# Expert weights of a mixture-of-experts layer prepared two blocks ahead instead of all at once, and routing one-hots marked on one engine instead of two

### What is the reference?

```python
x = x + 0.5 * ffn(layernorm(x))      # call 0
x = x + attn(layernorm(x))
x = x + 0.5 * ffn(layernorm(x))      # call 1

def ffn(x):                          # E, K = 12 experts, 3 per token; 256 -> 640 -> 256
    probs = softmax(x @ Wr + br)
    top_vals, top_idx = top_k(probs, K)
    ew = softmax(top_vals)
    out = 0
    for e in range(E):
        sel = top_idx == e
        mask = sel.any(axis=-1)
        w_e = sum(where(sel, ew, 0)) / max(sel.sum(), 1)
        h = relu(x @ w1[e] + b1[e]) @ w2[e] + b2[e]
        out = out + mask * (w_e * h)
    pooled = out.mean(axis=1)
    phi = sigmoid(relu(pooled @ Wp1 + bp1) @ Wp2 + bp2)
    return out * (1 - (phi > 0.7) * 0.8)
```

### Which lines change?

- **Preparation beside the blocks.** In call 0 the high and low parts of expert b+2 are made during block b, for the first ten blocks. A block's first layer waits only until expert b has its parts (`first(b, q, prepared)`, `w_lo` 8, 12, 16, ...); block b never needs a later expert, since every expert now gets at least one block (the first of `steps` is -1). The sums of squares of the last experts, and the scales of experts 6 to 11, move behind the first blocks' steps.
- **The bias.** In call 0 ACT multiplies `b2` by `wexp`, expert by expert (`weighted_b2`), instead of POOL; DVE's `weigh` waits for its own expert's. In call 1 it stays on POOL.
- **One-hots.** `OHB` has one half instead of two, in float16: ACT multiplies by the token's number plus one (`token1`), four instructions of 210 columns per group. POOL marks nothing. PE's 48 table matmuls have 70 columns instead of 140.
- **Order of the routing.** The softmax of the picked values goes behind `token`; the matmul that sums `EWS` goes behind the first block's transposes (`expert_weights`). POOL waits for the cleared sums after its first four gathers.

The diff, cut to its core:

```diff
@@ POOL, routing and gathers
-                for g in range(ASSIGN // GROUP):
-                    pool.wait_ge(raw_ready, 4 * f + g + 1)
-                    nc.gpsimd.tensor_tensor(
-                        OHB[:, g * GROUP:(g + 1) * GROUP, NT:2 * NT], OHR[g % 2],
...
-                pool.wait_ge(sums_cleared[f], 16 * LANES * (1, CLEARS)[f])
                 pool.wait_ge(table_ready, f + 1)
                 pool.wait_ge(xn_stored, 64 * (f + 1))
                 for b in range(LAG):
-                    if f == 0 and b == 2:
-                        weigh_b2(0, 0, E)
...
                     gather(f, b)
+                pool.wait_ge(sums_cleared[f], 16 * LANES * (1, CLEARS)[f])
@@ ACT, routing
                 for g in range(ASSIGN // GROUP):
                     act.wait_ge(raw_ready, 4 * f + g + 1)
-                    nc.scalar.activation(OHB[:, g * GROUP:(g + 1) * GROUP, 0:NT], OHR[g % 2], ACT.Identity,
-                                         scale=const("row")).then_inc(rows_marked, 1)
+                    for i in range(GROUP // K):
+                        at = g * (GROUP // K) + i
+                        ins = nc.scalar.activation(OHB[:, at * K:(at + 1) * K, :], OHR[g % 2][:, i * K:(i + 1) * K, :],
+                                                   ACT.Identity, scale=const("token1")[:, at:at + 1])
+                    ins.then_inc(marked, 1)
+                    if f == 0:
+                        square_sum(7 + g // 2, g % 2)
+                if f == 0:
                     act.wait_ge(scaled, 1)
+                    high_parts(0)
+                    for m in range(2):
+                        square_sum(9, m)
+            def weighted_b2(e):
+                nc.scalar.mul(b2w[:, bass.ds(e * D, D)], b2w[:, bass.ds(e * D, D)],
+                              wexp[:, bass.ds(e, 1)]).then_inc(b2w_ready, 1)
@@ ACT, blocks
                 high(0, 0)
+                if f == 0:
+                    high(1, 1)
+                    high_parts(1)
+                    for m in range(2):
+                        square_sum(10, m)
+                    relu(0, 0)
+                    act.wait_ge(b2_in, 16)
+                    act.wait_ge(w_ready, 1)
+                    high(2, 0)
+                    for m in range(2):
+                        square_sum(11, m)
+                    weighted_b2(0)
+                    weighted_b2(1)
+                    high_parts(2)
+                    weighted_b2(2)
+                    relu(1, 1)
+                    high_parts(3)
+                    weighted_b2(3)
+                    act.wait_ge(scaled, 2)
+                    with act.Fori(1, PREP) as j:
+                        for q in range(2):
+                            b = j * 2 + q
...
+                            relu(b, q)
+                            high_parts(j * 2 + (q + 2))
+                            weighted_b2(j * 2 + (q + 2))
@@ PE, blocks
                 transposes(0, 0)
+                expert_weights()
                 transposes(1, 1)
-                if f == 0:
-                    pe.wait_ge(w_lo, 4 + 4 * E)
-                first(0, 0)
+                if f == 0:
+                    first(0, 0, 8)
+                    for b in range(2):
+                        transposes(b + 2, b)
+                        first(b + 1, 1 - b, 4 * b + 12)
+                        if b == 0:
+                            pe.wait_ge(xl_ready, FREE + 3)
+                            norms(1)
+                        second(b, b)
+                        if b == 0:
+                            pe.wait_ge(scaled, 2)
+                    with pe.Fori(1, PREP) as j:
+                        for u in range(2):
+                            transposes(j * 2 + (u + 2), u)
+                            first(j * 2 + (u + 1), 1 - u, j * 8 + (4 * u + 12))
+                            second(j * 2 + u, u)
@@ DVE, blocks
                 low(0, 0)
                 low(1, 1)
+                if f == 0:
+                    low_parts(1)
                 split(0, 0)
                 for u in range(2):
                     low(u + 2, u)
+                    if f == 0 and u == 0:
+                        scales(1)
+                    if f == 0:
+                        low_parts(u + 2)
                     split(u + 1, 1 - u)
-                    if u == 0:
-                        dve.wait_ge(b2w_ready, (1, 3)[f])
+                    if f == 0 or u == 0:
+                        dve.wait_ge(b2w_ready, (u + 1, E + 2)[f])
                     weigh(u, u)
+                    if f == 0 and u == 0:
+                        bias_scales(1)
+                        block_scales(slice(E // 2, E))
+                if f == 0:
+                    with dve.Fori(1, PREP) as j:
+                        for u in range(2):
+                            low(j * 2 + (u + 2), u)
+                            low_parts(j * 2 + (u + 2))
+                            split(j * 2 + (u + 1), 1 - u)
+                            dve.wait_ge(b2w_ready, j * 2 + (u + 1))
+                            weigh(j * 2 + u, u)
@@ DVE, before the blocks
                 routing(f)
-                if f == 0:
-                    low_parts(0, E // 2)
-                    scales(1)
-                    low_parts(E // 2, E)
-                    bias_scales()
                 blocks(f)
```

More of the change, by code:

```diff
@@ L240, in build @@
         EWS = carve(T * E)
-        TOT = carve(E * T)
         INC = carve(E * T)
@@ L565, in build, with norm_sums @@
         TB = bank[6].rearrange("p (k t) -> p k t", k=KC)
+        def norm_sums(half):
+            return bank[6][:, E * half:E * (half + 1)]
         def hidden(q, c):
@@ L774, in routing @@
                     pe.wait_ge(onehot_ready, 4 * f + g + 1)
-                    pe.wait_ge(rows_marked, 4 * f + g + 1)
-                    pe.wait_ge(tiles_marked, 4 * f + g + 1)
+                    pe.wait_ge(marked, 4 * f + g + 1)
                     for a in range(GROUP * g, GROUP * (g + 1)):
-                        ins = matmul(bank[3][:, 0:2 * NT], OHA[:, a, :], OHB[:, a, :], a == 0, a == ASSIGN - 1)
+                        ins = matmul(bank[3][:, 0:NT], OHA[:, a, :], OHB[:, a, :], a == 0, a == ASSIGN - 1)
                 ins.then_inc(table_psum, 1)
-                pe.wait_ge(weight_ready, f + 1)
-                matmul(bank[2][:, 0:T * E], ones[:, :], EWS, True, True).then_inc(counted, 1)
-                if f == 0:
-                    norms(1)
             def blocks(f):
@@ L793, in transposes, with expert_weights, first @@
                     ins.then_inc(transposed, 1)
-                def first(b, q):
+                def expert_weights():
+                    pe.wait_ge(weight_ready, f + 1)
+                    matmul(bank[2][:, 0:T * E], ones[:, :], EWS, True, True).then_inc(counted, 1)
+                def first(b, q, prepared=None):
                     e = pe.value_load(eob[0:1, bass.ds(b, 1)], min_val=0, max_val=E - 1)
+                    if prepared is not None:
+                        pe.wait_ge(w_lo, prepared)
                     pe.wait_ge(xl_ready, FREE + f * NB + b + 1)
@@ L1070, in bias_scales @@
-            def bias_scales():
+                for n, (raw, cut) in enumerate(((W1, w1h), (W2, w2h))):
+                    dve.wait_ge(w_hi, e * 2 + (n + 1))
+                    dve.wait_ge(w_lo, e * 4 + (2 * n + 2))
+                    for piece in range(2):
+                        at = piece * (SLOT // 2)
+                        v.scalar_tensor_tensor(cut[:, bass.ds(e * (2 * SLOT) + (SLOT + at), SLOT // 2)],
+                                               raw[:, bass.ds(e * SLOT + (SLOT + at), SLOT // 2)],
+                                               scale_of(e, n),
+                                               cut[:, bass.ds(e * (2 * SLOT) + at, SLOT // 2)],
+                                               ALU.mult, ALU.subtract).then_inc(w_lo, 1)
@@ L1080, in bias_scales, with block_scales @@
+            def block_scales(es):
+                step(nc.vector.tensor_tensor(wsc[:, es], wexp[:, es], dsc[:, es], ALU.mult))
                 step.settle()
@@ L1258, in blocks @@
                 dve.wait_ge(w_ready, f + 1)
-                step(v.tensor_tensor(wsc[:, :], wexp[:, :], dsc[:, :], ALU.mult))
-                step.settle()
+                block_scales((slice(0, E // 2), slice(0, E))[f])
                 def low(b, q):
```

146 lines of the change are left out of this document (68 added, 78 removed).

### Where does the old version spend its time?

The page is one execution under the profiler, slowest core; times in us unless marked ns, Lnnn a source line. Parts: engine busy times, 40 slices in busy tenths (PEclk is TensorE's granted clock), DMA queues, the critical chain, the costliest instruction groups (busy, mean ns, idle before and its releaser), DMA issues.

```text
span 898.7 us, 20863 instructions
## 1 busy us (share of the span) xinstructions
PE 699.3 (78%) x6526; PEld 611.6 (68%) x6527; DVE 545.9 (61%) x1067; ACT 304.1 (34%) x656; POOL 452.8 (50%) x313
## 2 busy tenths in 40 slices
PE   1330069999999999368999997139999999999835
PEld 1220059998888888266777785128999999899734
DVE  6899864455554555137888878964545555455513
ACT  3758733333333333002232222113333333433200
POOL 0054018888888886401000000166888888888520
PEclk9655579999999999757999997559999999999965
DMA  9995004555555555441000002022444444444363
GB/s 308 378 361 186 12 24 77 99 114 91 110 99 105 106 92 100 93 135 43 2 0 0 0 1 94 0 94 54 69 78 71 75 76 76 76 73 74 53 172 132
DMA packets 76736, 85.49 MB, mean 95 GB/s; under 512 B 6944, under 2 KB 68384, under 8 KB 76320
## 3 DMA queue, kind: packets, MB, share of 16 engines
q0 software_dynamic: 26880, 36.72, 24.8%
q1 hardware_dynamic: 49824, 48.37, 16.3%
HBM read 50.98 MB, written 34.08 MB: 95 GB/s over the span
## 4 chain that ended last, share of the span: by engine, by line
PE 71%; DVE 8%; issue 3%; DMA 3%; ACT 1%; POOL 0%; DVEq 0%; SPq 0%; ACTq 0%; POOLq 0%
PE PS L729 66%; PE PS L791 3%; DMA A<-expert_sums 1%; DMA expert_sums<-A,place 1%; DVE A L1212 1%; DVE A L1209 1%; DVE A L1380 1%; DVE A L1122 1%; ACT A L697 1%; DVE X L1335 1%; PE PS L871 0%; DVE A L1272 0%; DVE A L1270 0%; PE PS L891 0%; POOL expert_sums L511 0%
## 5 line engine op out<-in xcount | busy, mean ns | idle before, releaser
L729 PE MATMUL PS<-W,A 128*128 (+1 forms) x2228 | 277.6, 281 | 14.6 <-DVE A L1380 7.4
L729 PE MATMUL PS<-A,W 128*128 128x256 f16 (+1 forms) x2356 | 278.6, 277 | 0.8 <-ACT A L617 0.5
L511 POOL DMA_INDIRECT expert_sums<-A,place x140 | 226.5, 1618 | 72.8 <-issue 39.0
L729 PEld LDWEIGHTS PS<-W,A 128*128 128x128 f16 (+1 forms) x2228 | 227.6, 104 | 46.1 <-DVE A L1380 8.3
L729 PEld LDWEIGHTS PS<-A,W 128*128 (+1 forms) x2356 | 237.7, 110 | 29.1 <-issue 1.2
L496 POOL DMA_INDIRECT A<-xn_rows,token x140 | 178.0, 1272 | 93.2 <-issue 40.8
L697 ACT ACTIVATE A<-PS,b1s 128x256 f32<-128x256 f32 x350 | 135.5, 478 | 198.8 <-PE PS L729 198.8
L1270 DVE CAST A<-A 128x1280 f16<-128x1280 f32 x70 | 58.3, 833 | 229.9 <-ACT A L697 229.9
L1272 DVE TENSOR_TENSOR A<-A 128x1280 f16<-128x1280 f32 x70 | 104.5, 1493 | 2.4
L729 PE MATMUL PS<-A 32*128 32x128 f32 (+3 forms) x1248 | 73.6, 292 | 37.1 <-POOL A L534 35.7
L729 PEld LDWEIGHTS PS<-A 32*128 32x128 f32 (+3 forms) x1248 | 56.8, 153 | 51.4 <-issue 43.0
(11 more groups left out here) (158 smaller groups left out, 443.5 us busy)
## 6 DMA issues: line engine op xcount, KB each, us to landing
W<-w SPq DMA_DIRECT2D x24, 640.0 KB, 11.0
A<-expert_sums SPq DMA_DIRECT2D x16, 512.0 KB, 7.6
expert_sums<-zeros SPq DMA_DIRECT2D x2, 2304.0 KB, 18.9
expert_sums<-zeros SPq DMA_DIRECT2D x12, 384.0 KB
xn_rows<-A SPq DMA_DIRECT2D x8, 512.0 KB, 7.2
A<-b SPq DMA_DIRECT2D x2, 1536.0 KB, 9.9
A<-xn_rows,token POOLq DMA_INDIRECT x140
expert_sums<-A,place POOLq DMA_INDIRECT x140, 3.8
```

Of the source, the lines that this page charges most:

```text
L511: nc.gpsimd.indirect_dma_start(sums_dram[f][q][:, :], bass.IndirectOffsetOnAxis(ap=place[:, at:at + 1], axis=0), YO[q][:, u * D:(u + 1) * ...
L729: return nc.tensor.matmul(out_, l, r, start=start, stop=stop_, skip_group_check=True)
```

### What were the times without the change?

| | us |
|---|---|
| median of 3 runs | 900.64 (897.62 to 901.39) |
| the profiled execution | 900.55 |
| its span, first to last instruction | 898.7 |
| PE busy | 699.3 (78%) |
| DVE busy | 545.9 (61%) |
| POOL busy | 452.8 (50%) |
| ACT busy | 304.1 (34%) |

### What happened to the run time?

The edit saved 4.8% of the run time.

The changed kernel took 855.95 us (median of 4 runs, 855.09 to 859.53), the kernel before, beside it, 900.22: a ratio of 0.952, 95% interval 0.949 to 0.955. The forecast was 854.5. Its profiled execution took 856.17 us, with a span of 854.4 instead of 898.7. The sum, though, is right for partly wrong reasons. This table of start times, from the timelines of both profiled executions, shows where the 44.3 us came from. T(b) are the transposes of block b; T(3) begins when `second(0)` has ended.

The account below looks back on a forecast made before the run. PE was taken to bound the blocks, DVE the stretch before call 0's, and DVE, held up by POOL, the routing. 42.5 - 2.6 + 6.2 = 46.1 us off 900.55 gave 854.5; range 846 to 870.

Parts of the forecast that it names:

- Change 1: Routing, both calls: one-hots gain 4.16 us, softmax behind `token` 3.14; `token` 7.3 earlier, call 1 gains 6.2 net.
- ACT's marking: Routing: at most 1.9 us a group, 2.9 to 3.4 with call 0's sum of squares; hidden behind the one-hots, cost 0.
- the loss through `wexp`: Before `low(0)`, after `token`: the sum of `EWS` and small DVE steps give back 1.0 to 1.1 us.
- Change 2: Start of call 0's blocks: `second(0)` ends at 90.3 instead of 132.77, 42.5 us earlier.
- the prediction's upper bound: Start of call 0's blocks: `second(0)` ends at 95 if gathers crawl until the clearing of the sums is over.
- predicted wait for `b2`: Call 0, ACT after `relu(0)`: done at 78.8, it waits until `b2` lands at 80.7.
- Change 3: Preparation beside call 0's first ten blocks: 7.25 us a block, a loss of 2.6 us in all.
- rival 2: Call 0's ten prepared blocks: POOL bounds them at 8.0 to 9.7 us each, 7 to 24 lost, 859 to 876; chance 0.17.
- the row of 0.96: Profile before: a gather beside low parts took 0.96 us, read as not slowed by DVE, against another's 1.77.
- rival 4: First blocks: PE idles between them, clock stays 0.50, a block takes 10.9 us, 39 lost, 891; chance 0.04.
- rival 3: Prepared blocks: preparation not hidden, PE waits for low parts, 9.75 us a block, 27.6 lost, 879; chance 0.05.
- rival 5: Call 0: POOL falls behind and stays the bound to its end, 89 us lost against 48.7 gained, 941; chance 0.02.

Follow-up runs that it names:

- pool_marks: Changed kernel with a POOL marking product per group put back beside the one-hots in both calls: 869.68 us.
- late_clear2: Changed kernel with SP clearing call 0's sums only after the load of `b2` and the first two blocks' transposes: 855.00 us.
- late_clear: Changed kernel with SP issuing the clearing of call 0's sums behind the load of `b2` instead of ahead of it: 857.67 us.
- half_scatter: Changed kernel with one of POOL's two scatters dropped in call 0's first ten blocks, those rows missing from the sums: 849.99 us.
- split_tt: Changed kernel with the subtraction of `split` made in two instructions of 640 columns instead of one of 1280, in all blocks: 857.79 us.

### Why was the prediction right, and where it wasn't?

**Change 1** held in both terms. One-hots of 1.03 in every group and 2.62 a group were read off the one group that POOL left alone; `token` came 7.1 and 7.5 us earlier against 7.3; call 1 netted 6.3 against 6.2. pool_marks shows the cause. That ACT's marking would hide was right (1.55 a group); the loss through `wexp` was right to 0.1 by T(3).

**Change 2**, 42.5 against 42.5, is partly luck. The chain was the right one (ACT from `high(1)` to the second squares, then `norms`), but the gathers landed 3.6 to 4.8 us late beside the clearing, as the prediction's upper bound feared (late_clear2). The predicted wait for `b2` took up most of that, and `second(0)` at the high clock the other 1.4.

**Change 3** is the step that failed: 2.6 predicted, 10.1 measured. DVE was sized well: 6.85 us a block where it ran without a pause (starts of the low parts at 95.50, 102.37 and 109.19), against 6.73 to 7.15. Its lag at T(3) was not counted: 2.1 of the 10.1 are lost by T(6), with no transposes waiting for a gather, and late_clear, which reaches T(3) 2.1 us later, reaches T(6) only 0.3 later. The largest part, 5.7, is POOL's, which was mis-sized. The text had its four transfers at 7.4 us a block, above PE's 6.99, and explained that away with a stretch of settling in; it then took 7.25 as nearer to DVE's sum. But the plain rows above show POOL at 6.95 without a pause, and half_scatter that the blocks run at 6.99 as soon as POOL is relieved. So it was rival 2's mechanism, at its cheapest, 7.9 against the 8.0 to 9.7 written there, on 11 steps rather than ten. The sign in the text for it, transposes waiting for gathers after the fourth block, is there, though short (0.16 to 0.65 us), since each wait starts from a PE that is itself late. One more piece was not priced at all: SP's burst. It stood in the order of the changed kernel (SP waits on `w_lo`, too), and the last two steps, 8.62 and 7.68, lose 2.3.

**The Trainium skill's rule** that the prediction weighed ("SBUF — State Buffer", Who interferes with whom) spoke for rival 2, and the row of 0.96 was taken against it. That row was misread: the gather began at 79.66, in a pause of DVE between two low parts (timeline of before):

```profile
79.77 0.88 DVE L1064 SCALAR_TENSOR_TENSOR W<-W,wscale  x1 [0.47 <-ACT W L588]
```

So both rows fit the rule: a gather that begins beside no such instruction takes 0.98, one that begins inside one ends 0.90 after its end, a scatter 1.45. With DVE busy for nearly all of a block, the second case had to be the usual one. The prediction chose by the best row instead of by how often DVE is free.

**What paid it back.** 5.5 us came from stretches that the change doesn't touch: 1.1 in loading the sums, 2.0 at the start of attention, 1.6 in and after the last `second`, 0.8 in blocks. None was predicted, so that the total came within 1.5 us of the forecast is luck: change 3 lost 7.5 more than forecast, and these gave most of it back. Without them the time would have been about 862, still in the range. The chances in the prediction add up to 1.02, a slip that changes nothing here.

**The other rivals** are excluded by rows: the clock is 1.00 from T(3) to T(14) (rival 4), `first` waited for a low part twice, for 0.9 us in all (rival 3), and steps are 6.98 from T(14) on (rival 5).

### What carries over to other kernels?

Before you call work on one engine hidden, add up the engine that has to get a word in beside it: here POOL's issues, their gaps, and for each the time to the end of the DVE instruction that it will meet. An engine whose rows show only issue gaps has no slack, whatever its busy share says (POOL: 40.30 of 47.64 from T(6) to T(12)). Follow every wait on a semaphore that the change moves: SP's loads came in one burst because the counter they waited for now ends later.

### What did the runs show of the hardware?

**Clock.** At the start of attention and in the last layer the granted clock differs between executions with no edit there. Stretches of 12 us from the last update of x on (columns as above), of before, the changed kernel and split_tt:

```profile
406.00:418.00 12.00, 9.65 (x65) 8.09 (x66) 7.27 (x14) 3.43 (x9) 2.13 (x3) 0.57 0.12 49
```

```profile
372.00:384.00 12.00, 9.79 (x94) 8.46 (x94) 8.69 (x16) 3.59 (x11) 2.15 (x3) 0.81 0.10 42
```

```profile
372.00:384.00 12.00, 10.02 (x67) 8.46 (x68) 7.07 (x14) 3.06 (x9) 2.16 (x3) 0.58 0.07 31
```

Of the 14 profiles seven need 16.5 to 16.9 us from the start of that update to the statistics of the first tile, the other seven 18.7 to 19.4; the last `second` of call 1 takes 3.45 in seven and 4.95 to 5.11 in seven, that of call 0 3.45 in five and 5.11 in nine. I read this as the moment at which the clock rises from 1.2 to 2.4 GHz relative to the work; no run here tests it. It blurs comparisons by 2 to 4 us, which is why the steps were compared.

**POOL's transfers.** An indirect transfer of 128 rows costs POOL 0.98 us as a gather and 1.57 as a scatter when undisturbed, and 0.30 lies between two. One that begins inside a low part, cast, subtraction or `tensor_scalar` on DVE also waits for that instruction's end. `weigh` and `low`, which read PSUM, do not hold it up: the scatter at 138.04 began inside a `weigh` (to 138.55) and took 1.57. Whether a whole block fits depends on which transfer begins in which instruction, so POOL's time per block jumps (6.95, 7.65, 7.94) rather than growing evenly with DVE's work.
